# Two of 195 superblocks of a graph layer have their source rows picked by TensorE instead of gathered by GpSimd

**Profiler page.** The page is one execution under the profiler, slowest core; times in us unless marked ns, Lnnn a source line. Parts: engine busy times, 40 slices in busy tenths (PEclk is TensorE's granted clock), DMA queues, the critical chain, the costliest instruction groups (busy, mean ns, idle before and its releaser), DMA issues.

```text
span 1974.9 us, 19272 instructions
## 1 busy us (share of the span) xinstructions
PE 913.3 (46%) x3921; PEld 736.4 (37%) x3922; DVE 701.2 (36%) x1730; ACT 134.3 (7%) x384; POOL 1477.7 (75%) x1573
## 2 busy tenths in 40 slices
PE   6962353535353535353535353535353535333335
PEld 2322343434343434343434343434343434333334
DVE  7863232333333333232324242424242323222213
ACT  4540000000000000000000000000000000000000
POOL 7777777777777777777777777777777777777775
PEclk9985676757576757576767575767575666655657
DMA  9961221221122222222121222212221222122522
GB/s 312 325 224 51 52 53 52 54 52 54 53 53 53 53 53 52 53 53 53 53 53 52 53 53 53 53 53 54 52 54 52 54 52 54 52 53 53 164 53 55
DMA packets 95310, 144.73 MB, mean 73 GB/s; under 512 B 27337, under 2 KB 57539, under 8 KB 95219
## 3 DMA queue, kind: packets, MB, share of 16 engines
q0 software_dynamic: 50016, 102.50, 19.7%
q1 hardware_dynamic: 40567, 38.92, 5.9%
q10 hardware_dynamic: 4636, 2.51, 0.5%
HBM read 111.73 MB, written 32.09 MB: 73 GB/s over the span
## 4 chain that ended last, share of the span: by engine, by line
POOL 70%; issue 23%; PE 4%; DMA 2%; DVE 1%; ACTq 0%; DVEq 0%; ACT 0%; SPq 0%; POOLq 0%
POOL messages L362 55%; POOL lists L362 14%; PE ps_y L752 3%; POOL early_x L348 1%; DMA message_table<-stage 1%; DMA acc<-in_x 1%; DVE stage L539 0%; PE ps_sum L743 0%; PE ps_sum L802 0%; PE ps_i L758 0%; DMA lists<-message_table,table_row 0%; ACT h L393 0%; SPq L311 0%; DVE acc L613 0%; ACTq L378 0%
## 5 line engine op out<-in xcount | busy, mean ns | idle before, releaser
L362 POOL DMA_INDIRECT messages<-message_table,table_row x1155 | 1090.0, 944 | 352.0 <-issue 352.0
L802 PE MATMUL ps_sum<-messages,lists 128*128 128x128 f32 x1776 | 393.4, 411 | 626.1 <-DMA messages<-message_table,table_row 626.1
L802 PEld LDWEIGHTS ps_sum<-messages,lists 128*128 128x128 f32 x1776 | 364.7, 314 | 653.4 <-issue 653.3
L613 DVE SCALAR_TENSOR_TENSOR acc<-ps_sum,own_tile,acc x203 | 70.9, 349 | 781.8 <-PE ps_sum L802 679.3
L362 POOL DMA_INDIRECT lists<-message_table,table_row x288 | 272.1, 945 | 87.8 <-issue 87.8
L802 PE MATMUL ps_sum<-lists 128*128 128x128 f32 x592 | 136.5, 424 | 218.8 <-DMA lists<-message_table,table_row 218.8
L623 DVE SCALAR_TENSOR_TENSOR lists<-ps_node,node_iota,dst_col 128x512 f32<-128x512 f32 x296 | 209.0, 747 | 63.7 <-PE ps_sum L802 38.3
L802 PEld LDWEIGHTS ps_sum<-lists 128*128 128x128 f32 x592 | 126.6, 325 | 228.8 <-issue 228.6
L802 PE MATMUL ps_sum<-messages,onehot 128*128 128x128 f32 x582 | 109.8, 365 | 174.0 <-DMA messages<-message_table,table_row 163.3
L651 DVE SCALAR_TENSOR_TENSOR ps_node<-node_iota,scaled_iota 128x128 f32<-128x128 f32 x200 | 72.1, 361 | 325.6 <-issue 306.1
L802 PEld LDWEIGHTS ps_sum<-messages,onehot 128*128 128x128 f32 x582 | 101.2, 270 | 182.6 <-issue 182.6
(11 more groups left out here) (83 smaller groups left out, 448.8 us busy)
## 6 DMA issues: line engine op xcount, KB each, us to landing
message_table<-stage SPq DMA_DIRECT2D x98, 256.0 KB
messages<-message_table,table_row POOLq DMA_INDIRECT x1155, 2.5
out<-acc SPq DMA_DIRECT2D x24, 256.0 KB
lists<-message_table,table_row POOLq DMA_INDIRECT x288
acc<-in_x SPq DMA_DIRECT2D x4, 896.0 KB
early_x<-in_x,src_col POOLq DMA_INDIRECT x120
acc<-in_x ACTq DMA_DIRECT2D x2, 896.0 KB, 10.0
acc<-in_x SPq DMA_DIRECT2D x1, 832.0 KB
```

The source lines that it names most:

```text
L362: pool.indirect_dma_start(messages[k][0:rows, t, :], None, table_rows, bass.IndirectOffsetOnAxis(ap=flat_rows[0:rows, at + t:at + t + 1], ...
L613: ins = nc.vector.scalar_tensor_tensor(out=rows, in0=sums, scalar=mine[:, bass.ds(place, 1)], in1=rows, op0=ALU.mult, op1=ALU.add)
L802: ins = nc.tensor.matmul(ps_sum[:, bass.ds(q % BANKS, 1), 0:d], onehots[k][:, t, :], messages[k][:, t, :], start=(t == 0), stop=(t == tile ...
```

**Timings so far.**

| | before |
|---|---|
| time, median of 3 runs | 1977.1 us (1976.52 to 1977.15) |
| profiled execution: time / span | 1976.64 us / 1974.9 us |
| GpSimd (POOL) busy | 1477.7 us, 75% |
| TensorE (PE) busy | 913.3 us, 46% |
| VectorE (DVE) busy | 701.2 us, 36% |
| ScalarE (ACT) busy | 134.3 us, 7% |
| mean granted TensorE clock | 0.662 |
| DMA moved | 144.73 MB, mean 73 GB/s |

**Computes.**

```python
h = jnp.maximum(_layernorm(x, axis=-1), 0.0)
# _L0_gnn_ref(h, [src, dst], edge_types, W, b), W 4 x 128 x 128, b 4 x 128
xs = h[src]
msgs = 0
for i in range(4):
    mask = (edge_types == i)[:, None]
    msgs = msgs + jnp.where(mask, xs @ W[i] + b[i], 0.0)
return x + segment_sum(msgs, dst, num_segments=12500)
```

**Patch.** Superblocks 15 and 16 are no longer gathered. In each of ten rounds of ten table superblocks, before every table superblock, 250 rows of x are loaded (50 such steps hold all 12500), VectorE compares the 1024 source numbers with the nodes in two one-hots of 125 x 1024, and TensorE adds rows x one-hots into two banks of PSUM. After five rounds the sums are copied, transposed and treated as an early superblock; then the same for the second. The rows of places, which VectorE wrote to PSUM before, are now written to SBUF, and the order of the loop is turned by three superblocks. In the diff the renamed arguments (`turn`), the semaphores and the small setup operations are left out.

```diff
+PICK_SBS = 2
+PICK_ROWS = 125
+PICK_TILES = 2
...
-    rounds = (full_sbs - EARLY_SBS) // SLOTS
+    first_sb = EARLY_SBS + PICK_SBS
+    rounds = (full_sbs - first_sb) // SLOTS
+    spare_sbs = full_sbs - first_sb - rounds * SLOTS
+    round_sbs = EARLY_ROUNDS * SLOTS
     early_tiles = EARLY_SBS * SB_TILES
+    keyed_tiles = first_sb * SB_TILES
+    pick_edges = SB_TILES * P
+    pick_nodes = PICK_ROWS * PICK_TILES
+    pick_steps = n_nodes // pick_nodes
+    pick_rounds = pick_steps // round_sbs
+    pick_from = EARLY_SBS - PICK_SBS * pick_rounds
...
+    zeros = lists[:, SLOTS * SB_TILES, :].bitcast(F32)
+    node_places = lists[:, SLOTS * SB_TILES + 1, :].bitcast(F32)
...
+    sb_x = SB_TILES * d
+    pick_src = flat_early[:, NARROW_ROUNDS * sb_x:(NARROW_ROUNDS + 1) * sb_x].bitcast(I32)
+    pick_onehot = [flat_early[:, (NARROW_ROUNDS + 1 + k) * sb_x:(NARROW_ROUNDS + 2 + k) * sb_x] for k in range(PICK_TILES)]
+    picked_t, picked_x = pick_onehot
+    pick_x = [h, h_t]
...
-    ps_node = ps("ps_node", [P, P])
+    ps_pick = ps("ps_pick", [P, 512])
     ps_mark = ps_y[0:1, 1, ydim - 1:ydim]
     release = ident[:, :].bitcast(mybir.dt.bfloat16)
-    ps_key = ps_i[:, :, :].rearrange("p t n -> p (t n)")
+    pick_sums = [ps_pick[:, :], ps_i[:, :, :].rearrange("p t n -> p (t n)")]
...
@@ sync
+            with sp.Fori(0, PICK_SBS) as j:
+                sp.wait_ge(pick_src_free, j + 1)
+                sp.dma_start(pick_src[0:PICK_ROWS, :], src[bass.ds((j + EARLY_SBS) * pick_edges, pick_edges)].rearrange(
+                    "(a e) -> a e", a=1).broadcast_to([PICK_ROWS, pick_edges])).then_inc(pick_src_loaded, 16)
+                with sp.Fori(0, pick_steps // 2) as c:
+                    for u in range(2):
+                        sp.wait_ge(pick_done, j * (pick_steps * PICK_TILES) + (c * (2 * PICK_TILES) + (u + 1) * PICK_TILES))
+                        sp.dma_start(pick_x[u][0:PICK_ROWS, :, :], x[bass.ds(c * (2 * pick_nodes) + u * pick_nodes, pick_nodes), :].rearrange(
+                            "(p k) f -> p k f", k=PICK_TILES)).then_inc(pick_loaded[u], 16)
...
@@ gpsimd
-                at = (EARLY_SBS + i * SLOTS + k) * SB_TILES
+                at = (first_sb + i * SLOTS + k) * SB_TILES
                 for t in range(tiles):
                     rows = edge_tail if at + t == full_edge_tiles else P
                     pool.indirect_dma_start(
@@ -366,7 +420,9 @@
             for i in range(rounds):
                 for k in range(SLOTS):
                     gather(i, k)
-            gather(rounds, 0, last_tiles)
+            for k in range(spare_sbs):
+                gather(rounds, k)
+            gather(rounds, spare_sbs, last_tiles)
...
@@ scalar
+            with act.Fori(0, pick_from) as i:
+                early_superblock(i, i, early_rows_of(i))
+            with act.Fori(0, PICK_SBS) as j:
+                with act.Fori(0, pick_rounds) as r:
+                    i = j * pick_rounds + r + pick_from
+                    early_superblock(i, i + j, early_rows_of(i))
+                act.wait_ge(pick_passed, j + 1)
+                for half in range(2):
+                    nc.scalar.copy(picked_t[:, half * 512:(half + 1) * 512], pick_sums[half]).then_inc(picked_copied, 1)
+                act.wait_ge(picked_turned, j + 1)
+                for half in range(2):
+                    nc.scalar.copy(picked_x[:, half * 512:(half + 1) * 512], pick_sums[half]).then_inc(picked_ready, 1)
+                act.wait_ge(picked_ready, j * 2 + 2)
+                early_superblock(j + EARLY_SBS, j * (pick_rounds + 1) + (pick_from + pick_rounds), picked_rows)
...
@@ vector
-                        in0=ps_node[:, :].unsqueeze(1).broadcast_to([P, z - a, P]),
+                        in0=node_places.unsqueeze(1).broadcast_to([P, z - a, P]),
...
-                    nc.vector.scalar_tensor_tensor(out=ps_node[:, :], in0=node_iota[:, :], scalar=node_iota[:, bass.ds(place, 1)],
+                    nc.vector.scalar_tensor_tensor(out=node_places, in0=node_iota[:, :], scalar=node_iota[:, bass.ds(place, 1)],
...
-                        nc.vector.scalar_tensor_tensor(out=ps_i[:, :, :], in0=node_iota[:, :].unsqueeze(1).broadcast_to([P, n_types, P]),
+                        nc.vector.scalar_tensor_tensor(out=key_places[:, :, :], in0=node_iota[:, :].unsqueeze(1).broadcast_to([P, n_types, P]),
...
+            def pick_step(made, at, src_loaded, rows_used, m):
+                if m == 0:
+                    dve.wait_ge(pick_src_loaded, src_loaded)
+                    dve.wait_ge(e_h_ready, rows_used)
+                for k in range(PICK_TILES):
+                    dve.wait_ge(pick_done, made + (m * PICK_TILES + k + PICK_TILES + 1))
+                    nc.vector.tensor_scalar(pick_onehot[k][0:PICK_ROWS, :], pick_src[0:PICK_ROWS, :],
+                                            flat_pick_node[0:PICK_ROWS, bass.ds(at + (m * PICK_TILES + k), 1)], None,
+                                            ALU.is_equal).then_inc(pick_onehot_ready, 1)
...
+            def early_round(i, turn, keys, picks=None):
+                for m in range(LAG, round_sbs):
+                    if picks is not None:
+                        pick_step(*picks, m - LAG)
+                    superblock(i * round_sbs + (first_sb + m), onehots[m % SLOTS], SB_TILES)
                     if m == LAG:
-                        early_rows(i)
+                        early_rows(i, turn, early_rows_of(i))
                     elif m == 2 * LAG:
-                        early_norm(i)
+                        early_norm(turn)
                 superblock(i, early_onehot, SB_TILES, keys)
-
+                for m in range(LAG):
+                    if picks is not None:
+                        pick_step(*picks, m + round_sbs - LAG)
+                    superblock(i * round_sbs + (first_sb + round_sbs + m), onehots[m % SLOTS], SB_TILES)
+
+            for m in range(LAG):
+                superblock(first_sb + m, onehots[m], SB_TILES)
             with dve.Fori(0, NARROW_ROUNDS) as i:
-                early_round(i, 2)
-            with dve.Fori(NARROW_ROUNDS, EARLY_SBS) as i:
-                early_round(i, SB_TILES // 2)
+                early_round(i, i, 2)
+            with dve.Fori(NARROW_ROUNDS, pick_from) as i:
+                early_round(i, i, SB_TILES // 2)
+            dve.wait_ge(e_h_ready, pick_from * SB_TILES)
+            dve.sem_inc(pick_src_free, 1)
+            with dve.Fori(0, PICK_SBS) as j:
+                with dve.Fori(0, pick_rounds) as r:
+                    i = j * pick_rounds + r + pick_from
+                    tiles = round_sbs * PICK_TILES
+                    early_round(i, i + j, SB_TILES // 2, ((j * pick_rounds + r) * tiles, r * tiles, j * 16 + 16, (i + j) * SB_TILES))
+                dve.wait_ge(pick_onehot_ready, j * (pick_steps * PICK_TILES) + pick_steps * PICK_TILES)
+                dve.sem_inc(pick_src_free, 1)
+                turn = j * (pick_rounds + 1) + (pick_from + pick_rounds)
+                dve.wait_ge(picked_ready, j * 2 + 2)
+                early_rows(j + EARLY_SBS, turn, picked_rows)
+                early_norm(turn)
+                superblock(j + EARLY_SBS, early_onehot, SB_TILES, SB_TILES // 2)
...
@@ tensor
+            def pick_step(made, loaded, m):
+                pe.wait_ge(pick_loaded[m % 2], loaded * 16 + (m // 2 + 1) * 16)
+                for k in range(PICK_TILES):
+                    pe.wait_ge(pick_onehot_ready, made + (m * PICK_TILES + k + 1))
+                    for half in range(2):
+                        ins = nc.tensor.matmul(pick_sums[half], pick_x[m % 2][0:PICK_ROWS, k, :],
+                                               pick_onehot[k][0:PICK_ROWS, half * 512:(half + 1) * 512], start=False, stop=False)
+                    ins.then_inc(pick_done, 1)
+
+            def early_round(i, turn, keys, picks=None):
+                for m in range(LAG, round_sbs):
+                    if picks is not None:
+                        pick_step(*picks, m - LAG)
+                    table_sb(i, m)
+                early_superblock(i, turn, keys)
+                for m in range(LAG):
+                    if picks is not None:
+                        pick_step(*picks, m + round_sbs - LAG)
+                    table_sb(i + 1, m)
+
+            for m in range(LAG):
+                table_sb(0, m)
+            with pe.Fori(0, NARROW_ROUNDS) as i:
+                early_round(i, i, 2)
+            with pe.Fori(NARROW_ROUNDS, pick_from) as i:
+                early_round(i, i, SB_TILES // 2)
+            pe.wait_ge(masks, 4)
+            with pe.Fori(0, PICK_SBS) as j:
+                for half in range(2):
+                    nc.tensor.matmul(pick_sums[half], zeros, flat_key, start=True, stop=False)
+                with pe.Fori(0, pick_rounds) as r:
+                    i = j * pick_rounds + r + pick_from
+                    done = j * pick_rounds + r
```

(126 more changed lines are left out.)

10 lines of the change are left out of this document (6 added, 4 removed).

**Outcome.** Run time went up by 4.0%.

The changed kernel takes 2054.8 us (median of 8 runs, 2051.7 to 2061.0) against 1976.8 us before (8 runs, 1976.4 to 1978.3): a ratio of 1.0396, interval 1.0384 to 1.0407. It is 78 us slower.

What follows compares the result with a forecast made beforehand. The prediction took GpSimd, issuing one indirect gather per 128 edges, to bound the kernel. From 1977.1 us it subtracted 19.9 for 16 gathers fewer and added 0.8, giving 1958 us, range 1953 to 1990.

Steps and rivals of the forecast that it cites:

- 16 gathers less: On GpSimd, two superblocks' gathers go, at 1.245 us each: 19.9 us less on the path that sets the end.
- The end behind the last gather: At the kernel's end, slightly more output is left to store: up to 1 us more.
- TensorE and VectorE have room for the picks: In the ten rounds, added products and one-hots raise TensorE to some 70% and VectorE to 55% busy, below GpSimd.
- The serial stretch at the end of a picked superblock: Copies, transposes, statistics and own sums after the picked sums: an estimated 25 us, which five slots of gathered rows should cover.
- The rows of places in SBUF do the same work as before: Places rows moved to SBUF: no added cost, since a places operation with both inputs there ran beside 944 ns gathers.
- Large one-input operations may hold up GpSimd: Rival: 200 large tensor_scalars delay GpSimd's descriptor writing, 0.3 us each, 60 us, giving 2018 us; less likely (slower: 0.29).

**Why the prediction was wrong.**

The forecast was 1958 us, faster, from 16 gathers less; the kernel took 2054.8 us, 78 us slower than before. **Main cause: VectorE's one-hots now read all their inputs from SBUF, and each that meets one of GpSimd's gathers at the wrong moment holds up GpSimd, which sets the pace. That costs 99 us, in two nearly equal halves: the rows of places in SBUF (the kernel before with that alone took 2027.4 us, 50.6 us more) and the picks' own one-hots (with their source numbers in PSUM instead, and both halves of the picked sums in one bank, the change took 2010.7 us instead of 2054.8). With node places and source numbers both in PSUM, and as many picks, products and loads as in the change (the halves in one bank again), it took 1965.9 us.**

Point by point:

- *GpSimd sets the pace, and 16 gathers less are worth 16 x 1.245 = 19.9 us.* Right. After the change GpSimd issues 1427 gathers instead of 1443, still with nothing but 0.305 us of issue between them. With node places and source numbers in PSUM the span was 12.4 us below that of the kernel before: 20.0 us gained, less 7.5 us in longer gathers, most of them at the keys' operations. The end behind the last gather, priced at up to 1 us more, grew by 0.3 us, from 15.5 to 15.8 us.
- *TensorE and VectorE have room for the picks.* Right. Between 800 and 1100 us TensorE is busy 209 us of 300 (70%, as forecast) and VectorE 136 (45%, 55% was forecast; the picks' one-hot takes 0.78 us, within the 0.7 to 1.1 estimated). Neither makes GpSimd wait: no idle time before a gather of table rows exceeds 0.4 us.
- *The serial stretch at the end of a picked superblock, an estimated 25 us, is covered by the slots.* Right. In the timeline after, for the first picked superblock, it runs from the products that close the picked sums to the superblock's own sums in PSUM, 1254.4 to 1279.9 us, that is 25.5 us, and gathers go on through it:

```profile
1254.42 2.08 PE L999 MATMUL ps_pick<-key_iota,lists 128*128 128x512 f32 x2
1254.59 0.95 POOL L416 DMA_INDIRECT messages<-message_table,table_row  x1 [0.30 <-issue]
...
1257.47 0.59 ACT L511 COPY early_x<-ps_pick 128x512 f32<-128x512 f32 x1 [28.38 <-PE ps_i L999]
```

- *The rows of places in SBUF do the same work as before, at no cost.* **This step failed: a cost of 51 us was put at nothing.** The same work, but from another place: before, a one-hot read the places from PSUM and only the destinations from SBUF. With both in SBUF and nothing picked, gathers go from 944 to 979 ns on average, 51 us in all. The proof offered was that a places operation with both inputs in SBUF had run beside gathers all along at 944 ns. That was a mean over 1443 gathers. One by one, the trace of the kernel before does show the effect: the operation is short (361 ns), and where it had begun before a gather and was still running 0.13 us into it, the gather took up to 124 ns more. Twelve gathers were longer for it, and they add up to 0.7 us.
- *Large one-input operations may hold up GpSimd; at 0.3 us each 60 us and 2018 us; less likely.* **The chance was misjudged, and the upper bound of 1990 us with it.** The mechanism was named, and its size was nearly right: with node places in PSUM, moving the source numbers there too took the kernel from 2013.3 to 1965.9 us, 47 us, or 0.24 us for each of the 200. The evidence against it was that gathers in the first stage took 948 ns on average, an excess of 0.5 us. The large ones of this sort in that stage were seven of 0.28 to 0.53 us and one of 0.42 us; at 0.24 us for 783 ns they could hardly have shown 1 us. Evidence that could not have told the two cases apart was counted as evidence against one, and part of that 0.5 us was the effect itself. This gather of the kernel before took 1.06 us, 0.11 us more than the others; the `tensor_scalar` ran until 0.24 us into it:

```profile
127.27 0.28 DVE L504 TENSOR_SCALAR stage<-lists 128x256 f32<-128x256 int32 x1
127.32 1.06 POOL L348 DMA_INDIRECT early_x<-in_x,src_col  x1 [0.30 <-issue]
```

  By the page "VectorE: DVE Perf Modes" of the Trainium skill, section "What auto-detection actually checks", a single-source operation from SBUF to SBUF whose outer sizes are even or equal takes the two-port mode; the trace agrees in so far as 1024 elements took 783 ns from SBUF and 1279 ns from PSUM.

The prediction thus named one half of the cost as an unlikely rival and denied the other; either half alone outweighs the 20 us gained.

**What to carry to other kernels.**

Where GpSimd's indirect gathers set the pace, count what VectorE does beside them: operations with two inputs in SBUF, and long single-input ones from SBUF to SBUF. A PSUM operand in place of one SBUF operand takes the conflict away, even if the operation gets longer (1279 instead of 783 ns here, and 44 to 47 us won). A tensor that lies in PSUM may lie there for that reason, so price its move before giving its bank away. And do not judge contention by the mean of the victim: look at the single gathers that overlap the suspect.

**What the runs showed of the hardware.**

- A two-input operation in SBUF holds a gather up only at the gather's start. In the kernel before with places moved to SBUF, 170 gathers began under a one-hot of destinations that was still running 0.15 to 0.65 us later. Each took longer by (end of the one-hot - start of the gather - 0.125 us), with a correlation of 0.9998. The 261 gathers that met such an operation only later, from 0.08 us ahead of their start on, lost nothing (-0.3 ns on average, at most 9 ns). One has to look at what ran before: the 153 gathers in which a one-hot began at 0.1 to 0.5 us took 160 ns more on average, but all of that in the 129 that another operation had met at their start; the other 24 lost nothing (-0.3 ns).
- The single-input one-hot of the picks (1024 elements, SBUF to SBUF) holds gathers up at a second moment as well. In the changed kernel, 36 gathers that it first met 0.1 to 0.46 us after their start ended 0.116 to 0.122 us behind it, 243 ns late on average. With the source numbers in PSUM its one-hots that began 0.1 to 0.5 us into a gather cost nothing (79 gathers, -0.4 ns).
- The other side pays only there. One-hots of 512 elements took 749 ns with both inputs in SBUF and 747 ns with one. But 26 one-hots of the picks that began 0.50 to 0.60 us into a gather took 914 ns, where most take 753, and 25 of the 26 gathers took 947 ns at most: then VectorE waited.
- The Trainium skill, page "SBUF — State Buffer", section "Who interferes with whom", says that a two-input operation in SBUF contends with a GpSimd operation's reads. The case agrees: 51 us over 1443 gathers. It also says that the one that starts first keeps the ports for its whole instruction. The gather did not: VectorE operations that began during it mostly ran at their usual length.
- Where the result of a two-input operation goes made no difference: the node-place operation held gathers up also while it wrote to PSUM (0.7 us in the kernel before). The keys' places operation (both inputs in SBUF, 753 ns) met 25 gathers of the kernel before and none was longer than 947 ns; in ten it had ended 0.12 us after the gather's start or sooner, in fifteen it began 0.28 us after it or later.
- The mean granted clock of TensorE rose from 0.662 to 0.781 (0.64 to 0.85 between 800 and 1100 us), with more for it to do; 128-column products took 377 ns on average instead of 411. None of it moved the end, as GpSimd sets it.
